# A transformer decoder block on eight cores: one normalisation pass folded away, and work handed to other engines

**Profile.** The page is one execution under the profiler, slowest core; times in us unless marked ns, Lnnn a source line. Parts: engine busy times, 40 slices in busy tenths (PEclk is TensorE's granted clock), DMA queues, the critical chain, the costliest instruction groups (busy, mean ns, idle before and its releaser), DMA issues.

```text
span 121.5 us, 3714 instructions; the slowest of 8 cores (119.0 to 121.5 us)
## 1 busy us (share of the span) xinstructions
PE 105.5 (87%) x1446; PEld 80.5 (66%) x1446; DVE 87.9 (72%) x218; ACT 73.3 (60%) x129; POOL 34.6 (28%) x45
## 2 busy tenths in 40 slices
PE   6599999698999887998889998888899999999930
PEld 6599676385768665645647655556677788989920
DVE  5455778603597122999898799999897769988881
ACT  4017484454869998187947676663989987275000
POOL 8935036050071015211471903000202020410720
PEclk9999999999999999999999999999999999999995
DMA  1884779998930443720101141100000000000022
GB/s 45 194 262 104 204 240 208 229 268 250 362 138 0 141 128 64 221 116 0 51 34 34 43 168 34 51 5 2 5 2 5 5 0 0 8 0 0 5 70 67
DMA packets 9555, 11.44 MB, mean 94 GB/s; under 512 B 3170, under 2 KB 7746, under 8 KB 9282
## 3 DMA queue, kind: packets, MB, share of 16 engines
q1 hardware_dynamic: 9538, 11.20, 32.8%
HBM read 6.63 MB, written 0.41 MB: 58 GB/s over the span
## 4 chain that ended last, share of the span: by engine, by line
PE 55%; DVE 17%; DMA 12%; ACT 6%; issue 4%; SPq 3%; POOLq 0%; ACTq 0%; DVEq 0%
PE slot L879 27%; DVE nmax_c L677 11%; PE tail L879 8%; PE attn L991 7%; DMA ctx_sb<-in_ctxT 4%; PE slot L975 4%; DMA wk_s_in<-in_wk_s 3%; DMA arena<-mrow_s 3%; PE slot L947 3%; PE tail L1020 3%; ACT prob L519 2%; SPq L348 2%; ACT kx_parts L485 2%; DMA qst_c<-qx_parts 2%; PE tail L1015 1%
## 5 line engine op out<-in xcount | busy, mean ns | idle before, releaser
L519 ACT ACTIVATE prob<-slot 128x800 f32<-128x800 f32 (+2 forms) x32 | 26.0, 839 | 8.9 <-PE slot L975 7.0
L677 DVE TENSOR_REDUCE nmax_c<-slot 100x2 f32<-100x722 f32 x32 | 28.1, 899 | 1.9 <-PE slot L947 1.6
L947 PE MATMUL slot<-kst_c,qst_c 64*100 64x361 f16 x64 | 10.3, 342 | 1.4 <-DVE nmax_c L677 0.8
L991 PE MATMUL attn<-prob,v_c 128*32 128x100 f32 (+1 forms) x384 | 11.4, 253 | 0.0
L440 POOL TENSOR_TENSOR power_cross<-veps_cross,exponents 100x2 f32<-100x2 f32 x4 | 2.8, 697 | 26.1 <-DVE veps_cross L764 26.1
L419 POOL TENSOR_TENSOR ctx_parts<-ctx_sb,ctx_parts 128x722 f16<-128x722 f32 x4 | 6.2, 1560 | 12.8 <-ACT ctx_parts L480 12.8
L975 PE MATMUL slot<-qst_c,kst_c 64*128 64x100 f16 (+1 forms) x192 | 8.2, 208 | 1.3 <-DVE nmax_c L677 0.8
L991 PEld LDWEIGHTS attn<-prob,v_c 128*32 128x32 f32 (+1 forms) x384 | 8.0, 109 | 1.9 <-issue 0.7
L424 POOL TENSOR_TENSOR kx_parts<-kx,kx_parts 128x722 f16<-128x722 f32 x4 | 6.2, 1554 | 9.8 <-ACT kx L485 9.8
L879 PE MATMUL slot<-wv_c_parts,ctx_parts 128*128 128x256 f16 (+1 forms) x72 | 8.5, 273 | 0.5 <-issue 0.5
L671 DVE TENSOR_REDUCE nmax_s<-slot 100x8 f32<-100x800 f32 x8 | 7.6, 983 | 1.3 <-PE slot L937 1.3
(11 more groups left out here) (132 smaller groups left out, 220.7 us busy)
## 6 DMA issues: line engine op xcount, KB each, us to landing
kst_c<-kx_parts SPq DMA_DIRECT2D x12, 180.5 KB, 3.1
ctx_sb<-in_ctxT SPq DMA_DIRECT2D x4, 361.0 KB, 4.8
w_raw<-in_w_up SPq DMA_DIRECT2D x1, 1024.0 KB, 7.5
w_raw<-in_w_down SPq DMA_DIRECT2D x1, 1024.0 KB, 6.3
arena<-k_parts SPq DMA_DIRECT2D x6, 100.0 KB, 3.0
arena<-q_parts SPq DMA_DIRECT2D x6, 100.0 KB, 4.5
qst_c<-qx_parts SPq DMA_DIRECT2D x12, 50.0 KB, 1.9
xT_sb<-in_xT SPq DMA_DIRECT2D x2, 200.0 KB, 5.1
```

Source lines behind the costliest of these rows:

```text
L519: act.activation(prob[n % PRING][0:keys, :, :], product(f"{step}_scores", b, u)[0:keys, :, 0:QUAD * TOK], ACT.Exp)\
L677: dve.tensor_reduce(nmax_c[b % 2][:, :, j], product("cross_max", b, j)[0:TOK, :, 0:CTX], AX.X, ALU.max, negate=True)\
L947: last = pe.matmul(dst[0:TOK, e, 0:CTX], qst_c[b][of_side(e), j * TOK:(j + 1) * TOK], kst_c[b % KBUFS][of_side(e), j * CTX:(j + 1) * CTX], ...
L991: last = pe.matmul(attn[rows, quad, 0:TOK], v_of(8 * half + 2 * quad + e), prob[n % PRING][0:keys, e, m * TOK:(m + 1) * TOK], start=first ...
```

**Old kernel.**

| | before |
|---|---|
| time, median of 3 runs | 123.51 us (123.46 to 124.15) |
| time of the profiled execution | 123.28 us |
| its span on the slowest core | 121.5 us |
| TensorE matmul (PE) busy | 105.5 us (87%) |
| TensorE weight load (PEld) busy | 80.5 us (66%) |
| VectorE (DVE) busy | 87.9 us (72%) |
| ScalarE (ACT) busy | 73.3 us (60%) |
| GpSimd (POOL) busy | 34.6 us (28%) |
| DMA | 11.44 MB, mean 94 GB/s |

**Task.**

```python
def block(x, ctx, mask):                      # x: 32 x 100 x 256, ctx: 32 x 361 x 256
    x = layernorm(x + self_attention(x))      # 16 heads of 16, no mask
    x = layernorm(x + cross_attention(x, ctx, mask))
    x = layernorm(x + ffn(x))                 # no gain or bias in the norms, eps = 1e-5
def ffn(x):                                   # 256 -> 1024 -> 256
    h = gelu(ternary_linear(x, w_up))
    return ternary_linear(h, w_down)
def ternary_linear(x, w):
    w_t = sign(w) * (abs(w) > 0.5 * mean(abs(w)))
    return (x / (rms(x) + 1e-8)) @ w_t.T
```

**Change tried.**

- `cross_norm` is gone: the rows of `x2` stay as they are after the residual. The feed-forward output is scaled so that it fits these rows (`hden` takes in the factor `power["cross"]`), and the last norm's epsilon is multiplied by the cross variance.
- The mask is read as bytes, without the float copy `keep`.
- Six of the eight `tern` parts go from VectorE to GpSimd, where each is two operations instead of one; four `h_lo` parts and one `xn_scale` go there too.
- `ctx_lo.0` and `ctx_lo.1` go from GpSimd to VectorE; some `ctx_hi`, `w_hi`, `qx_hi`, `xnT_hi`, `h_hi`, attention and transpose copies go from ScalarE to VectorE.
- Twelve loads are issued by ScalarE instead of the sync engine.
- All engines have new lists, and the PSUM slots are dealt out anew.

```diff
 ACT_TABLE = """
-k_hi.0 ctx_hi.0 q_hi.0 w_hi.wk_c q_hi.1 w_hi.wv_c k_hi.1 kx_hi.0 kx_32.0 vc_copy.0 ctx_hi.1 v_copy.0 kx_hi.1
-ident_half.0 kx_32.1 vc_copy.1 self_exp.0.0 self_exp.0.1 v_copy.1 self_attn_copy.0 self_exp.1.0 ctx_hi.2 self_exp.1.1
-self_oT.0 wsign.0 kx_hi.2 wabs.0 x1T_copy.0 kx_32.2 self_attn_copy.1 qx_32.0 self_exp.2.0 qx_hi.0 self_exp.2.1
...
+load.xT0 load.xT1 load.wk_c load.bk w_hi.wk_c k_hi.0 ctx_hi.0 load.wv_c k_hi.1 ident_half.0 q_hi.0 load.ctx1 q_hi.1
+load.wv_s kx_hi.0 kx_32.0 vc_copy.0 load.bv load.wo_c load.wo_s v_copy.0 kx_hi.1 kx_32.1 load.bo vc_copy.1 load.w_up
+self_exp.0.0 self_exp.0.1 v_copy.1 self_attn_copy.0 self_exp.1.0 ctx_hi.2 self_oT.0 self_exp.1.1 wsign.0 kx_hi.2
+kx_32.2 wabs.0 qx_32.0 self_exp.2.0 self_exp.2.1 vc_copy.2 self_exp.3.0 load.w_down self_exp.3.1 self_attn_copy.2
...
 DVE_TABLE = """
-ones_set.0 qset_s.0 spare.0 qset.0 k_lo.0 q_lo.0 w_lo.wk_c q_lo.1 vs_ones.0 w_lo.wv_c k_lo.1 mask_prep.0 smax_red.0.1
...
-self_resid.1 self_stats.1 w_thr.0 self_aggr.1 cmax_red.0.7 self_recip.2 self_o_norm.2 cmax_red.0.2 tern.0.2
-self_veps.1 cmax_red.0.0 self_norm.1 self_resid.2 cmax_red.0.5 cmax_red.0.1 tern.0.1 self_stats.2 cmax_red.0.6
...
-cmax_red.3.5 den.0 crow_hi.3 deninv.0 crow_lo.3 sx.0 crow_copy.3 xn_scale.0 tern.0.3 tern.0.0 cross_resid.1
-cross_stats.1 tern.1.3 cross_aggr.1 cross_veps.1 xnT_lo.0 tern.1.0 cross_recip.2 den.1 cross_o_norm.2 tern.1.1
-deninv.1 sx.1 xn_scale.1 cross_norm.0 cross_norm.1 cross_resid.2 cross_stats.2 cross_aggr.2 cross_veps.2 xnT_lo.1
-den.2 cross_recip.3 deninv.2 cross_o_norm.3 sx.2 h_lo.0.1 h_lo.0.0 xn_scale.2 tern.1.2 cross_resid.3 cross_stats.3
-cross_aggr.3 cross_veps.3 xnT_lo.2 gdiag.0 den.3 deninv.3 sx.3 h_lo.1.1 xn_scale.3 h_lo.1.0 cross_norm.3 hden.0
-xnT_lo.3 cross_norm.2 gdiag.1 hr.0 ffn_resid.0 hden.1 h_lo.2.1 h_lo.2.0 h_lo.3.0 hr.1 h_lo.3.1 ffn_stats.0 gdiag.2
...
+ones_set.0 spare.0 qset.0 vs_ones.0 mask_prep.0 qset_s.0 qset.2 qset.1 diag_set.0 w_lo.wk_c k_lo.0 ctx_lo.0 k_lo.1
+qset.3 q_lo.0 w_hi.wv_c w_lo.wv_c q_lo.1 ctx_hi.1 ctx_lo.1 smax_red.0.1 smax_red.1.0 smax_red.1.1 query_table.0
...
+srow_copy.1 x1T_copy.0 self_attn_copy.1 qx_hi.0 w_thr.0 self_recip.1 self_o_norm.1 self_oT.1 ctx_hi.3 self_resid.1
...
+self_norm.1 self_resid.2 cmax_red.0.3 cmax_red.0.5 tern.0.3 self_stats.2 self_aggr.2 qx_hi.1 cmax_red.0.4 self_recip.3
...
+cross_veps.0 crow_copy.3 den.0 deninv.0 sx.0 cross_resid.1 xn_scale.0 tern.1.2 xnT_hi.0 xnT_lo.0 cross_stats.1
...
 POOL_TABLE = """
-stack_ones.3 stack_ones.1 vc_ones.2 init_ident.0 stack_ones.0 stack_ones.2 ctx_lo.0 kx_lo.0 ctx_lo.1 kx_lo.1 ctx_lo.2
-vc_ones.1 self_pow.0 qx_lo.0 ctx_lo.3 x2_base.0 self_pow.1 qx_lo.1 self_pow.2 x2_base.2 kx_lo.2 vc_ones.0 self_pow.3
-x2_base.3 qx_lo.2 kx_lo.3 qx_lo.3 x2_base.1 cross_pow.0 cross_pow.1 cross_pow.2 cross_pow.3 hroot.0 hroot.1 hroot.2
-hroot.3 ffn_pow.0 ffn_pow.1 ffn_pow.2 ffn_pow.3
+init_ident.0 stack_ones.3 stack_ones.1 stack_ones.0 kx_lo.0 stack_ones.2 kx_lo.1 ctx_lo.2 vc_ones.0 self_pow.0 kx_lo.2
+qx_lo.0 tern.0.0 ctx_lo.3 tern.0.2 vc_ones.1 self_pow.1 qx_lo.1 self_pow.2 x2_base.2 tern.0.1 x2_base.1 x2_base.0
+kx_lo.3 vc_ones.2 self_pow.3 x2_base.3 tern.1.1 qx_lo.3 tern.1.0 tern.1.3 cross_pow.0 cross_pow.1 xn_scale.1 h_lo.0.1
+cross_pow.2 h_lo.0.0 cross_pow.3 hroot.0 h_lo.2.0 hroot.1 h_lo.2.1 hroot.2 ffn_pow.0 hroot.3 ffn_pow.1 ffn_pow.2
+ffn_pow.3
 SP_TABLE = """
-load.xT0 load.wk_s load.wq_s load.ctx0 load.xT1 load.bq load.bk load.wk_c load.mask k_stack.0.0 k_stack.0.1 load.wv_c
-k_stack.0.2 load.ctx1 q_stack.0.0 q_stack.0.1 q_stack.0.2 load.wv_s k_stack.1.0 k_stack.1.1 k_stack.1.2 load.wo_s
-k_cstack.0.0 load.x q_stack.1.0 k_cstack.0.1 q_stack.1.1 load.bv load.bo q_stack.1.2 k_cstack.0.2 load.wo_c srow_dma.0
-k_cstack.1.0 k_cstack.1.1 load.ctx2 k_cstack.1.2 load.w_up load.wq_c mask_dma.2 k_cstack.2.0 k_cstack.2.1 srow_dma.1
-load.ctx3 mask_dma.0 q_cstack.0.0 q_cstack.0.1 q_cstack.0.2 mask_dma.1 load.w_down q_cstack.1.0 q_cstack.1.1
...
+load.wk_s load.mask load.wq_s load.ctx0 mask_dma.2 load.bq k_stack.0.0 k_stack.0.1 k_stack.0.2 k_stack.1.0 q_stack.0.0
+q_stack.0.1 q_stack.0.2 q_stack.1.0 k_cstack.0.0 k_cstack.0.1 k_stack.1.1 k_stack.1.2 q_stack.1.1 load.wq_c
+k_cstack.0.2 srow_dma.0 k_cstack.1.0 k_cstack.1.1 q_stack.1.2 load.ctx2 k_cstack.1.2 load.x mask_dma.1 k_cstack.2.0
...
+        def ended(step, b=0, k=0):
+
+            for order, done in ((ACT_ORDER, act_done), (DVE_ORDER, dve_done), (POOL_ORDER, pool_done)):
+                if (step, b, k) in order:
+                    return done[step], nth(order, step, b, k)
...
+            def tern(k, part):
+                cols = quant_cols(part)
+                pool.wait_ge(*dve_n("w_thr", k))
+                if nth(POOL_ORDER, "tern", k, part) > 1:
+                    pool.wait_ge(pool_done["tern"], nth(POOL_ORDER, "tern", k, part) - 1)
+                pool.tensor_scalar(is_over[:], w_raw[k][:, cols], w_thr_sb[:, k:k + 1], None, ALU.is_gt).then_inc(made["over_set"], 1)
+                pool.wait_ge(made["over_set"], nth(POOL_ORDER, "tern", k, part))
+                pool.tensor_tensor(w_quant[k][:, cols], is_over[:], w_sign[k][:, cols], ALU.mult).then_inc(pool_done["tern"], 1)
...
-                dve.tensor_copy(keep[:], mask_u8[:]).then_inc(made["mask_made"], 1)
-                dve.wait_ge(made["mask_made"], KEEP)
-                dve.tensor_scalar(mask_add[:], keep[:], -1.0, MASK_ADD, ALU.add, ALU.mult).then_inc(made["mask_made"], 1)
-                dve.tensor_reduce(any_keep[:], keep[0:BATCH, :], AX.X, ALU.max).then_inc(made["mask_made"], 1)
+                dve.tensor_scalar(mask_add[:], mask_u8[:], -1.0, MASK_ADD, ALU.add, ALU.mult).then_inc(made["mask_made"], 1)
+                dve.tensor_reduce(any_keep[:], mask_u8[0:BATCH, :], AX.X, ALU.max).then_inc(made["mask_made"], 1)
...
                 dve.wait_ge(*dve_n("hr", b))
-                dve.wait_ge(*dve_n("cross_norm", b))
+                dve.wait_ge(*ended("xn_scale", b))
                 dve.wait_ge(*pe_n("down", b))
                 dve.scalar_tensor_tensor(out=x2[b][:], in0=product("down", b)[0:TOK, 0, 0:DIM], scalar=hr_sb[:, b:b + 1], in1=x2[b][:],
                                          op0=ALU.mult, op1=ALU.add).then_inc(dve_done["ffn_resid"], 1)
...
             def add_eps(kind, b):
                 dve.wait_ge(*dve_n(f"{kind}_aggr", b))
+                if kind == "ffn":
+
+                    dve.scalar_tensor_tensor(out=veps[kind][:, b, 0:1], in0=veps["cross"][:, b, 0:1], scalar=EPS,
+                                             in1=mv[kind][:, b, 1:2], op0=ALU.mult, op1=ALU.add).then_inc(dve_done[f"{kind}_veps"], 1)
+                    return
...
             def standardise(kind, b):
                 dve.wait_ge(*pool_n(f"{kind}_pow", b))
-                if kind == "cross":
-                    dve.wait_ge(*dve_n("xn_scale", b))
                 y = rows_of(kind, b)
                 dve.tensor_scalar(y, y, mv[kind][:, b, 0:1], power[kind][:, b, 0:1], ALU.subtract, ALU.mult)\
                    .then_inc(dve_done[f"{kind}_norm"], 1)
...
                 dve.wait_ge(*pool_n("hroot", b))
-                dve.tensor_scalar(hden_sb[:, b:b + 1], hroot_sb[:, b:b + 1], RMS_EPS, None, ALU.add).then_inc(dve_done["hden"], 1)
+                dve.tensor_scalar(hden_sb[:, b:b + 1], hroot_sb[:, b:b + 1], RMS_EPS, power["cross"][:, b, 0:1], ALU.add, ALU.mult).then_inc(dve_done["hden"], 1)
...
+            def ctx_lo(b, _):
+                dve.wait_ge(*ended("ctx_hi", b))
+                dve.tensor_tensor(ctx_parts[b % 2][:, 1], ctx_sb[b % CBUFS][:], ctx_parts[b % 2][:, 0], ALU.subtract)\
+                   .then_inc(dve_done["ctx_lo"], 1)
```

More of the change, by code:

```diff
@@ new lines @@
+self_max.3.0 self_scores.1.1 self_out.0 k_ctx.2 self_max_row.1 v_ctx.2 x1_turn.0 self_values.1.1 q_cross.0
+self_scores.2.0 self_scores.2.1 w_sum.0 self_turn.1 self_values.2.0 self_scores.3.0 self_scores.3.1 self_norm_turn.1
+self_values.2.1 self_out.1 cross_max.0.2 cross_max.0.7 self_turn.2 cross_max.0.0 k_ctx.3 self_norm_turn.2
+cross_max.0.6 self_out.2 cross_max.0.3 cross_max.0.5 x1_turn.1 self_values.3.0 q_cross.1 cross_max.0.4 self_values.3.1
+cross_max.0.1 self_turn.3 v_ctx.3 cross_max_row.0 cross_max.1.7 cross_max.1.0 self_norm_turn.3 cross_max.1.3
@@ new lines @@
+self_out.3 cross_scores.0.0 cross_max.1.2 x1_turn.2 cross_max.1.5 cross_scores.0.1 q_cross.2 cross_max.1.4
+cross_scores.0.2 cross_values.0.0 cross_values.0.1 cross_scores.0.3 cross_scores.0.4 w_sum.1 cross_values.0.2
+cross_max.1.1 cross_max.1.6 x1_turn.3 cross_scores.0.5 cross_values.0.3 cross_values.0.4 cross_max.2.1 cross_max.2.5
+cross_max_row.1 cross_values.0.5 q_cross.3 cross_max.2.4 cross_max.2.2 cross_scores.1.0 cross_max.2.0 cross_turn.0
+cross_scores.1.1 cross_max.2.3 cross_scores.1.2 cross_values.1.0 cross_max.2.7 cross_max.2.6 cross_scores.1.3
@@ new lines @@
+cross_norm_turn.0 cross_values.1.1 cross_max.3.2 cross_max.3.7 cross_scores.1.4 cross_out.0 cross_max.3.1
```

(118 more changed lines are left out.)

134 lines of the change are left out of this document (57 added, 77 removed).

**Outcome.** Slower: a run takes 10.1% more time than it did.

The change made the kernel slower: 138.94 us beside 124.15 us (medians of 5 runs each). From here on, times and ratios leave out executions in which one die ran longer at a lower clock and those over 1.5% above the fastest of their kernel, and in the profile after, cores 4 and 5, at a granted clock of 0.83 and 0.81, are not read. That leaves 136.4 and 137.0 us for the change, and a ratio of 1.101 with a 95% interval of 1.0941 to 1.1079.

A forecast was written before the change was run, and what follows sets the result against it. The prediction took TensorE to bound the kernel, busy 105.5 of 121.5 us, with only idle time to win. Terms of minus 0.7, 1.3 and 0.8 us sum to minus 2.8 us: 123.5 becomes 120.7 us, range 118.4 to 123.5 us.

The forecast's parts named there:

- the same matmuls cost the same time: TensorE over the whole kernel: busy 105.5 of 121.5 us with the same matmuls reordered, so only its idle time can be won.
- The term for the start: TensorE's wait for the first weights: issued by two engines, they land about 0.7 us earlier than 5.6 us; minus 0.7 us.
- The term for the 16-bit identity: Before the first score pass: TensorE's 1.3 us wait goes, as the new list makes the identity several units earlier; minus 1.3 us.
- The term for VectorE's relief: From 75 to 90 us, VectorE full: 6.1 us of work leaves it, winning half of TensorE's idle time there; minus 0.8 us.
- The way to the other side: Earlier up-weight load holds back the row maxima's transfer by about 4 us, leaving 124.7 us; slower by over 1%: chance 0.17.

**Why the prediction was wrong.**

**The main cause.** The prediction gave 120.7 us, with 118.4 to 123.5 us as its range; the kernel took 136.4 us and more. TensorE's data came late, and the lower clock followed. The new lists issue small transfers that TensorE waits for next later than before and beside bulk loads, the 1 MB up-weights above all, and ask at the start for data that has not landed. On the slowest core TensorE stood three times, 3.19, 4.46 and 3.35 us, each time for a transfer, and in the stretches of 10 to 15 us around and after these waits its clock was granted at 0.66, 0.70 and 0.78 on average. The span of that core is 15.7 us longer than that of the slowest core before: 7.3 us more idle time, and 8.4 us more for the same matmuls. With only the new loads and the new order of DMA issue, and all compute lists as before, the kernel took 139.5 us or more, beside 124.2 us for the kernel before. With the loads and the DMA order as before, the old start, and one VectorE unit moved out from behind a load, it took 125.6 to 126.7 us with nearly all the moved work in place. The code itself is neutral: with all lists as before the ratio was 0.9997.

**The first step that failed: the same matmuls cost the same time.** The prediction took TensorE's 105.5 us of busy time as given, because the matmuls stay the same in another order, and counted idle time alone, every term a wait that gets shorter. The same 1446 matmuls took 113.9 us on the slowest core, and idle time rose from 16.0 to 23.3 us. Busy time was not fixed here, as the new order opened waits of some microseconds and on that core the clock fell with each of the three.

**The term for the start, minus 0.7 us for weights that land earlier.** The mechanism was right, and its gain was there: the first projection matmul came at 4.3 us instead of 5.2 us on core 1. The step that failed was to end the term there. The new list asks for the second half of the tokens as its second unit, one unit earlier than before, and that half landed only at 9.4 us on core 1. The first score pass came 2.7 us later than before, not 0.7 us earlier (medians of the cores, 19.7 and 17.0 us).

**The term for the 16-bit identity, minus 1.3 us.** That wait fell from 1.3 us to 0.0, so the mechanism was right. In the change the gain was covered by the later waits. In the kernel of 125.6 to 126.7 us, where no such wait reaches 2.1 us, the unit that uses the identity came 5.8 us after the first score pass on five of the eight cores, instead of 7.1 us.

**The term for VectorE's relief, minus 0.8 us.** This failed in sign. The prediction let 6.1 us of work leave VectorE and expected TensorE to stand less in the later stages. VectorE was busy 90.4 us on the slowest core of the change, not less than the 87.9 us before, so on balance no work left it. In the kernel of 125.6 to 126.7 us the stretch from the first cross-attention score pass to TensorE's end, at full clock on seven of eight cores, took 69.5 us instead of 67.9 us. VectorE was busy 58.5 us there instead of 60.5 us, and TensorE stood about 5 us instead of 4.4 us. Of the 1.6 us some 0.5 us are this idle time; the rest is TensorE's busy time there, about half of that a unit of 16 matmuls that the new list has moved into this stretch. The slow quantisation on GpSimd (2.72 us a part instead of 0.74 us) is not shown to be the reason: back on VectorE the stretch took 70.9 us, though with the early waits still ahead of it. Which of the moved units costs the idle time stays open.

**The way to the other side.** The prediction did name the up-weight load meeting the row maxima in busy DMA engines, and put its price at 4 us and the time at 124.7 us. The collision is real, but it hit the last query rows rather than the row maxima, and not because the load came early: it left at 29.2 us on the slowest core, beside 28.3 us before, while the query rows left some 6 us later than before and then took 7.5 us. The step that failed is the price: one collision as a delay that is paid once. With TensorE's wait the clock fell as well. And when one transfer was freed, the wait went to the next one: with the query rows sent earlier to the third context (8.05 us to land), with the load sent later to the signs of the up-weights. Either move alone left the kernel 7 to 8% slower than before.

What stays open is how the loss on the DMA side divides between the second queue and the order. With thirteen loads on a second queue in nearly the old order the kernel took 2.5% more (0.3 to 4.6%); the new order on one queue with compute lists that fit it was not tried. Nor was there a run with the waits and without the lower clock, so the shares of the two, 7.3 and 8.4 us, are read from the trace of one core.

**What to carry to other kernels.**

Lists of an in-order engine and the order in which loads are issued are one schedule: every unit that waits for a load holds back all units behind it, so moving a load needs a look at what stands behind its consumer. Small transfers that the next matmul waits for should be sent ahead of bulk loads that are needed later; a second issuing engine gave them no way of their own here, as query rows on one queue took 7.5 us beside a load on the other. When a wait disappears in an experiment and the time stays, look for the next load in the chain before calling the first one harmless.

**What the runs showed of the hardware.**

GpSimd took 1.57 us to compare 512 float columns with a scalar and 1.16 us for the product of two 16-bit tiles of that width, 2.72 us in all for what VectorE does in one instruction of 0.74 us, 3.7 times as long.

The 100 KB of query rows took 7.5 us to land on the slowest core beside the 1 MB load, where none took more than 5.0 us with that load sent later. And the cores of one execution, with the same program, differed by 13.6 us in span (123.6 us at a mean granted clock of 0.986 to 137.2 us at 0.905), and by about 10 us in the executions of 136.4 and 137.0 us, where the kernel before had 2.5 us. The metric counts the slowest core, so part of the loss is this spread; why one core waits longer than another is not shown.
